# A transformer layer on eight cores: the down projection's residual, its first quarter by token halves, and waits of the front

**Trace summary.** One profiled execution on the slowest core, in us unless ns is written; L12 is line 12 of the kernel. 1 busy time (PEld: TensorE's weight loads), 2 busy tenths in 40 slices (PEclk: granted clock), 3 DMA queues, 4 the chain that ended last, 5 costly groups with the idle time before them and its releaser, 6 DMA issues.

```text
span 3085.9 us, 45794 instructions; the slowest of 8 cores (3075.3 to 3085.9 us)
## 1 busy us (share of the span) xinstructions
PE 2765.0 (90%) x17190; PEld 1557.2 (50%) x17190; DVE 1700.3 (55%) x2343; ACT 1554.9 (50%) x1447; POOL 134.8 (4%) x205
## 2 busy tenths in 40 slices
PE   0048999998999999739999999999999999999999
PEld 0023444444444444314445555555555557888888
DVE  3556565665422222622456666666666666565565
ACT  4773667743222221535446666666666665444443
POOL 0000000000000000140000000000000000010000
PEclk9989999999999999879999999999999999999999
DMA  9976445415477766694433333333333334455552
GB/s 309 340 247 223 151 152 196 158 51 155 111 173 170 175 157 137 170 267 141 164 137 137 137 133 132 134 136 137 137 137 137 136 134 150 156 183 172 164 164 97
DMA packets 97129, 501.23 MB, mean 162 GB/s; under 512 B 10256, under 2 KB 26768, under 8 KB 47504
## 3 DMA queue, kind: packets, MB, share of 16 engines
q1 hardware_dynamic: 69632, 396.58, 37.3%
q0 software_dynamic: 23824, 76.56, 11.5%
q10 hardware_dynamic: 3456, 25.17, 2.4%
HBM read 506.66 MB, written 25.17 MB: 172 GB/s over the span
## 4 chain that ended last, share of the span: by engine, by line
PE 77%; DMA 12%; ACT 4%; DVE 3%; issue 3%; POOL 0%; SPq 0%; ACTq 0%; DVEq 0%; POOLq 0%
PE pall L711 29%; PE pall L622 14%; PE pall L748 14%; DMA arena<-wqkv_u 6%; PE pall L676 6%; PE pall L659 4%; DMA arena<-x 3%; PE pall L598 3%; PE pall L557 2%; DMA arena<-wo_u 2%; PE pall L687 1%; PE pall L581 1%; DVE arena L994 1%; ACT arena L823 1%; ACT arena L814 1%
## 5 line engine op out<-in xcount | busy, mean ns | idle before, releaser
L711 PE MATMUL pall<-arena 128*128 128x512 bf16 x4096 | 907.2, 380 | 0.2 <-issue 0.2
L988 DVE TENSOR_TENSOR arena<-arena 128x2048 bf16<-128x2048 bf16 (+3 forms) x736 | 828.4, 1133 | 77.8 <-DVE arena L988 33.5
L923 ACT ACTIVATE arena<-arena 128x2048 bf16<-128x2048 f32 x192 | 366.7, 1910 | 568.3 <-DVE arena L988 566.6
L711 PEld LDWEIGHTS pall<-arena 128*128 128x128 bf16 x4096 | 395.9, 98 | 454.8 <-issue 3.1
L748 PE MATMUL pall<-arena 128*128 128x256 bf16 x4096 | 459.1, 273 | 0.0
L622 PE MATMUL pall<-arena 128*128 128x512 bf16 x2048 | 444.4, 380 | 0.7 <-DVE arena L1061 0.7
L748 PEld LDWEIGHTS pall<-arena 128*128 128x128 bf16 x4096 | 401.6, 98 | 47.2
L928 ACT ACTIVATE arena<-arena 128x2048 bf16<-128x2048 f32 x192 | 366.5, 1909 | 48.5 <-PE pall L711 39.1
L988 DVE TENSOR_TENSOR arena<-arena,pall 128x512 f32<-128x512 f32 (+1 forms) x322 | 203.9, 682 | 323.3 <-PE pall L622 320.5
L622 PEld LDWEIGHTS pall<-arena 128*128 128x128 bf16 x2048 | 200.7, 98 | 242.9 <-issue 3.1
L985 DVE TENSOR_SCALAR arena<-pall 128x128 bf16<-128x128 f32 (+2 forms) x195 | 64.9, 333 | 419.5 <-PE pall L676 417.3
(11 more groups left out here) (107 smaller groups left out, 2014.5 us busy)
## 6 DMA issues: line engine op xcount, KB each, us to landing
arena<-wgu_u SPq DMA_DIRECT2D x128, 1024.0 KB, 4.9
arena<-wqkv_u SPq DMA_DIRECT2D x64, 1024.0 KB, 5.9
arena<-wdn_u SPq DMA_DIRECT2D x64, 1024.0 KB, 6.7
arena<-wpr_u SPq DMA_DIRECT2D x64, 1024.0 KB, 5.0
arena<-wo_u SPq DMA_DIRECT2D x32, 1024.0 KB, 5.7
arena<-wup_u POOLq DMA_DIRECT2D x64, 512.0 KB, 6.9
arena<-wqkv_u ACTq DMA_DIRECT2D x24, 1024.0 KB, 11.9
arena<-x SPq DMA_DIRECT2D x16, 1024.0 KB, 8.8
```

The lines of the kernel that those rows point to most:

```text
L711: mm = e.matmul(pm[o % 5][:], kc(wqg[u % 3])[:, k, :], svq_t(k)[:, th * 512:(th + 1) * 512], start=k == 0, stop=k == KD - 1)
L923: e.activation(out=wab[u % 2], in_=stg[n % 2], func=AF.Abs).then_inc(S("tw_abs"), 1)
L988: return e.tensor_tensor(out=out, in0=a, in1=b, op=op)
```

**Starting point.**

| | us |
|---|---|
| time, median of 3 runs | 3090.91 (3089.74 to 3324.5) |
| the profiled execution, its own time | 3087.49 |
| its span, slowest core (the others 3075.3 to 3081.9) | 3085.9 |
| TensorE busy, matmul | 2765.0 (90%) |
| VectorE, ScalarE busy | 1700.3, 1554.9 |

**Computes.**

```python
# BitNet attention and FFN inside the first residual block
x1 = x + bitlinear(ctx, o_w)                  # bitlinear: activations rounded to 8 bits by a scale per token
hn = rmsnorm(x1, ffn_norm_w)                  # (127 / max abs of the row), weights to -1, 0, 1 by mean abs
gate, val = jnp.split(hn @ ffn_up_w.T, 2, axis=-1)
return x1 + bitlinear(jax.nn.silu(gate) * val, ffn_down_w)

# the whole
x = x + _L0_attn_ref(_layernorm(x, axis=-1), ...)   # qkv, rope, block attention, o, up, down
x = x + _L0_ffn_ref(_layernorm(x, axis=-1), ...)    # ternary gate/up and proj, groups of 64
```

**Change tried.**

- The sum y1 + x is made in HBM: eight accumulating transfers of 1 MB from x onto `x2_hbm`, issued on the GpSimd queue among the up weights. In the down stage the residual is read once, in 32 pieces ordered by quarter.
- The last four up units run first half by first half, then second half by second half. Each half of the tokens has its own maximum, scale, and rounding pass; the first down quarter runs over all contraction tiles for tokens 0 to 511 and then for the others.
- The attention norm weight is loaded as one row and spread over the partitions by four matmuls; the rope tables are loaded behind the qkv weights of the means.
- In the attention stage a unit's cast and its sign pass stand in two consecutive slots, the slots of the loads move by one, and the first two slots of each v group take two units for two tiles each. The transposes of the first context row move to another bank and slot.

```diff
...
-    y1_hbm = nc.dram_tensor("y1_hbm", [T, D], F32, kind="Internal").ap()
+    x2_hbm = nc.dram_tensor("x2_hbm", [T, D], F32, kind="Internal").ap()
...
-    anw_s = PV(48, 128, D, F32)
+    anw_s, anw_row = PV(48, 128, D, F32), PV(184, 1, D, F32)
...
-        return 82 + n - 44 if n >= 44 else 2 * n - 6
+        return 81 + n - 44 if n >= 44 else 2 * n - 7
 
     def or_slot(k):
-        return 19 + 4 * k
+        return 20 + 4 * k
...
+    dgm = PV(176, 128, 512, F32)
+    dtmp = [PV(178 + 4 * i, 128, 512, F32) for i in range(2)]
+    cbc = [PV(180 + 4 * i, 128, 512, F32) for i in range(2)]
...
+        if u < 4 or u >= 60:
+            return 2 * (u - u % 4) + 4 * th + u % 4
         return 2 * u + th
...
+        if u >= 60:
+            return 4 * th + u - 60
...
+    def one_half(m):
+        return m < 2 or m >= 30
 
     def sv_o(m, th):
 
-        if m < 2:
-            return 2 * th + m
+        if one_half(m):
+            return 2 * (m - m % 2) + 2 * th + m % 2
         return 2 * m + th
 
-    SV_ORDER = [(m, th) for th in range(2) for m in range(2)] + [(m, th) for m in range(2, 32) for th in range(2)]
+    def down_done(n, tc):
+
+        if n < 8:
+            return 32 * (tc // 4) + 4 * n + tc % 4 + 1
+        return 8 * n + tc + 1
+
+    SV_ORDER = sorted(((m, th) for m in range(32) for th in range(2)), key=lambda x: sv_o(*x))
...
+        e.dma_start(out=anw_row, in_=anw_in).then_inc(S("anw_ld"), 16)
         for t in range(2):
             e.dma_start(out=x_s[t], in_=x_in[t * 128:(t + 1) * 128, :]).then_inc(S("x_ld%d" % t), 16)
-        for dst, src in ((identb, idb_in), (identf, idf_in), (quad, quad_in), (octm, oct_in), (maskb, mask_in),
-                         (anw_s, anw_in)):
+        for dst, src in ((identb, idb_in), (identf, idf_in), (quad, quad_in), (octm, oct_in), (maskb, mask_in)):
...
-            if i == 20:
-                for dst, src in ((cosS, cos_in), (sinS, sin_in)):
-                    e.dma_start(out=dst, in_=src).then_inc(S("rope_ld"), 16)
+        for dst, src in ((cosS, cos_in), (sinS, sin_in)):
+            e.dma_start(out=dst, in_=src).then_inc(S("rope_ld"), 16)
...
+            if n >= 8 and n % 4 == 0 and n < 8 + 4 * NTC:
+                t = (n - 8) // 4
+                e.wait_ge(S("y1_st"), 16 * NTC)
+                e.dma_start(out=x2_hbm[t * 128:(t + 1) * 128, :], in_=x_in[t * 128:(t + 1) * 128, :],
+                            accum_op=ALU.add, max_dma_last_dim=8192).then_inc(S("x2_add"), 16)
+        e.wait_ge(S("x2_add"), 16 * NTC)
+        for w in range(4):
+            if w:
+                e.wait_ge(S("dn_t"), 64 * (w - 1) + 8)
+            for tc in range(NTC):
+                e.wait_ge(S("dn_rnd"), 32 + 4 * tc + w + 1)
+                e.dma_start(out=x2_row(tc)[:, w, :],
+                            in_=x2_hbm[tc * 128:(tc + 1) * 128, w * 512:(w + 1) * 512]).then_inc(S("x2r_ld%d" % w), 16)
...
-    def residual_add(e, j):
-        tc, w = j // 4, j % 4
-        e.wait_ge(S("xp_ld%d" % (j % 4)), 16 * (j // 4 + 1))
-        e.dma_start(out=x2_row(tc)[:, w, :], in_=y1_hbm[tc * 128:(tc + 1) * 128, w * 512:(w + 1) * 512],
-                    accum_op=ALU.add).then_inc(S("x2r_ld%d" % w), 16)
...
-        e.wait_ge(S("const_ld"), 96)
         e.wait_ge(S("ones"), 6)
+        e.wait_ge(S("anw_ld"), 16)
+        for w in range(4):
+            e.matmul(pm[w][:], ones128[0:1, :], anw_row[:, w * 512:(w + 1) * 512], start=True, stop=True).then_inc(
+                S("anw_bc"), 1)
+        e.wait_ge(S("const_ld"), 80)
...
-            if kind == "v":
-                n = 12 * a + j
-                e.wait_ge(S("rnd"), rnd_n["u", n])
+            if kind == "v" and th == 0 and j < 2:
+                for kq in range(2):
+                    e.wait_ge(S("rnd"), rnd_n["u", 12 * a + kq])
+                    if kq:
+                        at_middle(s)
+                    for ti in (2 * j, 2 * j + 1):
+                        v_tile(s - j, a, th, kq, ti)
+            elif kind == "v":
+                e.wait_ge(S("rnd"), rnd_n["u", 12 * a + j])
...
+        def max_turn(h):
+            e.wait_ge(S("up_max"), 62 + 2 * h)
+            for j in range(4):
+                mm = e.transpose(pm[4 * h][:, j * 128:(j + 1) * 128], maxacc[:, (h * 4 + j) * 128:(h * 4 + j + 1) * 128],
+                                 identf)
+            mm.then_inc(S("mx_tr"), 1)
+
+        def max_cast(h):
+            e.wait_ge(S("mx_dg"), h + 1)
+            e.matmul(pm[4 * h + 1][:], ones128, dgm, start=True, stop=True).then_inc(S("mx_bc"), 1)
+
+        for u in range(4, 60):
             up_half(u, 0)
             up_half(u, 1)
-
-        e.wait_ge(S("up_sv"), 64)
-        e.wait_ge(S("up_max"), 64)
-        for b in range(2):
-            for j in range(4):
-                mm = e.transpose(pm[b][:, j * 128:(j + 1) * 128], maxacc[:, (b * 4 + j) * 128:(b * 4 + j + 1) * 128],
-                                 identf)
-            mm.then_inc(S("mx_tr"), 1)
-        e.wait_ge(S("mx_dg"), 1)
-        for b in range(2):
-            e.matmul(pm[2 + b][:], ones128, dtmp[0][:, b * 512:(b + 1) * 512], start=True, stop=True).then_inc(
-                S("mx_bc"), 1)
-
-        for w in range(3):
-            for qd in range(8):
-                n = 8 * w + qd
+        for u in range(60, 64):
+            up_half(u, 0)
+        up_half(60, 1)
+        max_turn(0)
+        up_half(61, 1)
+        up_half(62, 1, None, max_cast)
+        up_half(63, 1)
+
+        def down_tile(n, tc, bank):
+            for kk in range(4):
+                k = 4 * (n % 8) + kk
+                mm = e.matmul(pm[bank][:], svq_t(k)[:, tc * 128:(tc + 1) * 128],
+                              dnq[n % 8][:, kk * 512:(kk + 1) * 512], start=k == 0, stop=k == DN_K - 1)
+            return mm
+
+        for th in range(2):
+            for n in range(8):
+                e.wait_ge(S("dn_q"), n + 1)
+                e.wait_ge(S("dn_rnd"), 32 * th + 4 * n + 4)
+                for tc in range(4 * th, 4 * th + 4):
+                    down_tile(n, tc, tc).then_inc(S("dn_t"), 1)
...
+        def round_a(n):
+            if ("u", n) in p1_n:
+                return
+            src = weight_of("u", n)
+            if n >= 8:
+                e.wait_ge(S("fst_ld%d" % (ST["u", n] % 2)), 16 * (ST["u", n] // 2 + 1))
+            e.activation(out=src, in_=src, func=AF.Identity, scale=sw["qkv"], bias=cMAG).then_inc(S("rnd_a"), 1)
+
+        def round_b(kind, n):
+            src = weight_of(kind, n)
             if (kind, n) in p1_n:
                 e.wait_ge(S("p1"), p1_n[kind, n])
             else:
-                if n >= 8:
-                    e.wait_ge(S("fst_ld%d" % (ST[kind, n] % 2)), 16 * (ST[kind, n] // 2 + 1))
-                A(e.activation(out=src, in_=src, func=AF.Identity, scale=sw[w], bias=cMAG))
-                A.wait()
+                e.wait_ge(S("rnd_a"), ra_n[n])
...
+            if s - 1 in U_AT:
+                round_b("u", U_AT[s - 1])
+            if s in OR_AT:
+                round_b("or", OR_AT[s])
             if s in U_AT:
-                round_w("u", U_AT[s], "qkv")
-            if s in OR_AT:
-                round_w("or", OR_AT[s], "o")
+                round_a(U_AT[s])
...
+        def scale_made(h):
+            e.wait_ge(S("mx_tr"), h + 1)
+            c = slice(4 * h, 4 * h + 4)
+            C(red(mxt[:, c], pm[4 * h].rearrange("p (t f) -> p t f", t=4), ALU.max))
+            C.wait()
+            C(ts(mxi[:, c], mxt[:, c], 1e-5, None, ALU.max))
+            C.wait()
+            C(ts(a_dn[:, c], mxi[:, c], 1.0 / 127.0, isw["dn"], ALU.mult, ALU.mult))
+            C(e.reciprocal(c8[:, c], mxi[:, c]))
+            C.wait()
+            C(ts(c8[:, c], c8[:, c], 127.0))
+            C.wait()
+            if h:
+                e.wait_ge(S("mx_bc"), 1)
+            tt(dgm.rearrange("p (t f) -> p t f", t=4), identf.unsqueeze(1).broadcast_to([128, 4, 128]),
+               c8[:, c].unsqueeze(2).broadcast_to([128, 4, 128]), ALU.mult).then_inc(S("mx_dg"), 1)
+
+        def scale_cast(h):
+            e.wait_ge(S("mx_bc"), h + 1)
+            C(e.tensor_copy(cbc[h], pm[4 * h + 1][:]))
+            C.wait()
+
+        def rounds(h, ks):
+            cs = slice(512 * h, 512 * h + 512)
+            step = {}
+            for k in ks:
+                j = 32 * h + k
+                if j >= 2:
+                    e.wait_ge(S("dn_rnd"), j - 1)
+                step[k] = C(tt(dtmp[k % 2], sv_t(k)[:, cs], cbc[h], ALU.mult))
+                if k > ks[0]:
+                    C.wait(step[k - 1])
+                    ts(svq_t(k - 1)[:, cs], dtmp[(k - 1) % 2], MAGIC, MAGIC, ALU.add, ALU.subtract).then_inc(S("dn_rnd"), 1)
+            C.wait()
+            k = ks[-1]
+            ts(svq_t(k)[:, cs], dtmp[k % 2], MAGIC, MAGIC, ALU.add, ALU.subtract).then_inc(S("dn_rnd"), 1)
+
         for m2 in range(32):
+            if m2 == 31:
+                scale_made(0)
+                scale_cast(0)
```

(105 more changed lines are left out.)

42 lines of the change are left out of this document (11 added, 31 removed).

**Estimate beforehand.** The prediction took TensorE to bound the kernel almost everywhere, 2765 of 3086 us busy, with the change acting where it stands still. 3090.9 - 45 - 4 - 9 + 1 gave about 3034 us, range 3014 to 3056.

**After the run.** Change in run time: +1.0%.

The changed kernel takes 3122.54 us (median, lowest 3119.86) against 3091.74 for the kernel before in the same series; the ratio is 1.0103 with a 95% interval of 1.0084 to 1.0123. It is slower by 1%, where 3034 us was forecast. The profiled execution has a span of 3121.0 us on its slowest core, 3100.4 to 3121.0 over the cores.

What follows compares the result with a forecast made beforehand.

Steps and rivals of the forecast that it cites:

- The first down quarter: Between the end of up and the second down quarter: residual summed in HBM, VectorE's rounding then the bound, 45 us saved.
- The front: DMA-bound start: the norm weight's 1 MB goes, 1 MB of tables moves behind the means, 4 us saved.
- The attention stage: The v units' waits for banks, 10.9 us, and for a cast, 4.2 us, can mostly go: 9 us saved.
- The up stage: 8 MB of accumulation beside DMA 66% busy, on the up weights' queue: 1 us lost.
- The share of DMA time, 66% busy: In the up stage, the DMA load beside which 8 MB of accumulation was to cost 1 us.
- the ring of up weights: In the up stage, up weights run three units of 6.9 us ahead; with accumulation on their queue, 1 us lost.
- the forecast's own strongest way to a slower kernel: In up, each 1 MB accumulation holds the weights' queue over 30 us, TensorE loses some 10 us at each of eight: 3115 us.
- all four terms: Whole kernel: first down quarter 45 us saved, front 4 saved, attention stage 9 saved, up stage 1 lost.
- the two misses: The attention stage, forecast to save 9 us, and the up stage, forecast to lose 1 us.

**Why the prediction was wrong.**

**The main cause.** The kernel was forecast at 3034 us and took 3122.5, against 3091.7 before. It got slower because the change's new slots in the attention stage start most weight loads one slot later against their use. The weights come in through two landing buffers, and a load waits for the sign pass of the load two before it. The change made qkv casts one slot earlier with the sign pass in the slot after, and the wo units one slot later; this took one slot from the lead of two loads in three, which had been two slots (a slot took 4.9 us on average in slots 16 to 57 before). VectorE now came to wait for a wo weight 1.5 us after the load was issued, where it had been 5.8 us (medians), and such a load landed 4.9 us after its issue. While VectorE waited, the passes behind it in its program waited too, the row maxima and bank evacuations among them; ScalarE's exponentials waited 139.5 us for VectorE in place of 83.8. ScalarE's sign passes stand behind the exponentials and free the buffers: six of the 16 wo loads were issued 4 to 6 us after VectorE had come to wait for them. VectorE's waits for wo weights went from 31.0 to 83.7 us, and the stage from 462.4 to 529.3 us. With the slots and the divided pass undone, and all else of the change kept, the stage took 453.0 us and the kernel 3050.4 us; the kernel before with these alone took 3163.7 us; and a third landing buffer for slots 18 to 57, with every slot of the change kept, brought slots 16 to 57 from 258.1 to 202.2 us and left the slots behind them as they were (195.5 and 196.3 us). Some 9 us of the loss are one wait that the third buffer did not touch: TensorE waited 16.2 us for the sum of the wo weights' mean where it had waited 6.9, since VectorE, by its order in the trace, now casts one qkv unit ahead of that sum. No run undid this alone.

The Trainium skill, page "DMA: Bandwidth & Descriptors", section "Rules for kernel authors", asks for the DMA to be issued early and its semaphore to be waited for late. The trace agrees: with one slot in place of two between the release of a buffer and its next use, VectorE waited 83.7 us for wo weights in place of 31.0.

**Step by step.**

- *The first down quarter, 45 us saved from a residual made in HBM and VectorE as the new bound.* Right, and 7 us better than forecast: the stretch lost 52.0 us by the medians of the cores, and from the end of up to the second quarter it took 80 us, where 83.5 had been worked out and 128.3 was the time before. A rounding pair of 512 tokens was forecast at 1.1 us; its two passes took 0.691 and 0.420 us and followed each other every 1.13 us. The share of the parts had not been stated: the residual alone, put into the kernel before, gave 49.8 us, so the token halves gave 2. They let the first matmul start 19 us sooner, but 64 half passes take 64 x 1.13 = 72 us where 32 whole ones take 32 x 1.93 = 62, so the last pass ended 74 us after up either way. What followed was the last read of the residual with halves and the last matmuls of the quarter with whole passes, and the second quarter began 79.6 and 82.4 us after up.
- *The front, 4 us saved.* About right. The first v matmul came 3.0 us earlier by the medians (195.8 against 198.8). Over the changed kernel and four variants of it with the same front this reading is 195.8 to 198.9, over the kernel before and two variants 198.8 to 201.9, so single pairs differ by more or less, and the middle ones (197.4 and 200.6) by 3.2.
- *The attention stage, 9 us saved.* This is the step that failed: +67 us. It was worked out from the waits that the new order of the v tiles can remove, and nothing was set against it for the moved slots. Whose sign pass frees a buffer, and how many slots lie between that and the first read of the next load, was not counted. The size of the part that was counted came out: with the slots undone the stage is 9.4 us shorter than before (453.0 against 462.4). But that is in part luck. The 9 us were to come from 10.9 us of waits of the v matmul for the bank multiplications and 4.2 us for the first cast; with the slots undone the first were still 5.5 us and the second still 4.2, so they explain 5.4 of the 9.4. Where the rest comes from was not tried apart and stays open.
- *The up stage, 1 us lost.* Mis-sized: 18.6 us. The share of DMA time, 66% busy, was taken as room enough, and the ring of up weights as a reserve of three units. But each accumulating transfer of 1 MB landed 25.3 us after its issue, the up weights in that stretch 19.2 us after theirs and not 6.6, and that is close to the 3 x 6.9 = 21 us of the ring. TensorE waited 11.9 us for up weights, where it had not waited at all, and was busy 451.0 us in place of 445.3, at a granted clock of 0.99 in place of 1.00 (medians of the cores). Without the eight transfers up took 451.3 us, so they cost 16.7. This was the forecast's own strongest way to a slower kernel (over 30 us each, 80 us lost), and it came in at a fifth of that size: the transfers landed after 25.3 us and not over 30, and TensorE lost 2 us at each and not 10. It was not what made the kernel slower: with it and without the slots the kernel takes 3050.4 us.

The down weights that SyncE issued landed in 14.0 us in place of 6.5 as well, though they are on another queue. The Trainium skill, same page, section "Issuing engines are not separate DMA queues", states that transfers issued by different engines run on the same 16 DMA engines and interleave; the trace agrees, with these engines busy 0.82 of the up stage in place of 0.65.

With all four terms as measured the sum is 3090.9 - 52.0 - 3.0 + 66.9 + 18.6 = 3121.4 us, against 3122.5 measured. With only the two misses put right it would be 3128, since the down stage gained 7 us more than forecast.

**What to carry to other kernels.**

When a schedule of slots moves, write down for each load the pass that frees its buffer and the pass that reads it, and compare the distance with the time to landing in the trace. Here loads that land after 5 us had 5.8 us before and 1.5 us afterwards, the stage lost 67 us, and one more buffer gave 56 back in slots 16 to 57, where there was room for it. Look also at what stands behind a pass that waits for a load, in the program of the same engine: here the sum that TensorE needed in slot 17 stood behind a cast that had moved ahead of it, and the wait for it grew by 9 us. Earlier first work on a stage is worth little when the last piece decides: the token halves started TensorE 19 us sooner and ended the stretch 2 us sooner.

**What the runs showed of the hardware.**

- An accumulating transfer of 1 MB from HBM to HBM, issued by GpSimd beside weight loads, landed 25.3 us after issue (median of eight). A cast load of 512 KB on the same queue needed 19.2 us in that stretch and 6.4 without them, and a plain 1 MB load of SyncE 14.0 against 6.5.
- Where TensorE waited more in the attention stage, its granted clock was lower as well: 0.89 of full speed in slots 16 to 57 of the changed kernel's slowest core, 0.95 in the same slots with the third buffer, and matmul busy time there is 198.32 against 184.83 us for about the same number of matmuls (1042 and 1053 in the records). So some 13 of the 56 us that the buffer gave back in these slots were slower matmuls and not idle time.
